# Perceiver stack: the first four weight chunks of the second cross attention are asked for ahead of the rotation table

## The diff under test

SyncE asks for the two chunks of D1's first region and the first two of its second region before it waits for `x_ready` and asks for the rotation table and the first context. The second region's loop then runs from its third chunk on. GpSimd waits for the table after the splits of the second region's first six chunks, ahead of the first step on the context, and no longer ahead of D1's first chunk.

```diff
             for region in REGIONS:
-                if region[1] == starts["D1"]:
-
+                if region[1] == starts["D1"] + 2:
+
+                    stage, n0, at0, widths, reps = region
+                    run_region(sp, (stage, n0, at0, widths, 1), load)
                     sp.wait_ge(x_ready, 4 * 3)
                     sp.dma_start(rope_k[:, :, :, :], rope_k_in.rearrange("a p k d -> p a k d")).then_inc(tables_in, 16)
                     sp.dma_start(kv[:, :, :], ctx_in[0]).then_inc(ctx_loaded, 16)
+                    region = (stage, n0 + len(widths), at0 + P * sum(widths), widths, reps - 1)
...
                 _, n0, at0, widths, reps = region
-                if n0 == starts["D1"]:
-                    pool.wait_ge(tables_in, 16)
                 if reps == 1:
                     run_region(pool, region, split)
                 else:
...
                                           3 if part < 4 else 2), split)
+                        if part == 0:
+                            pool.wait_ge(tables_in, 16)
                         next(steps)
```

## The computation

```python
x = x + _L0_ffn_ref(_layernorm(x), ...)
x = x + _L1_xattn_ref(_layernorm(x), ctx_512, Wq, w_kc_q, w_kc_kv, W_qr, W_kr, Wo)

def _L1_xattn_ref(hidden_q, kv_c, ...):      # 16 heads
    q_hk = (hidden_q @ Wq.T).reshape(Bv, Sv, H, K)
    q_big = jnp.einsum('bshk,hkq->bshq', q_hk, w_kc_q)
    q_big = _apply_rope(q_big, sin_q[None, :, None, :], cos_q[None, :, None, :])
    kv_r = _apply_rope(kv_c, sin_k[None], cos_k[None])
    q_r = jnp.einsum('bshq,hqr->bhsr', q_big, W_qr)
    k_r = jnp.einsum('bld,hdr->bhlr', kv_r, W_kr)
    attn = jax.nn.softmax(jnp.einsum('bhsr,bhlr->bhsl', q_r, k_r), axis=-1)
    ...
```

## The kernel as it stood

| what | value |
|---|---|
| time, median of 3 | 1566.93 us (1565.11 to 1569.76) |
| profiled execution, its own time | 1566.68 us |
| span in the profile | 1564.9 us |
| TensorE busy | 1428.9 us (91%) |
| VectorE busy | 1046.9 us (67%) |
| GpSimd busy | 701.9 us (45%) |
| chain that ended last, by engine | PE 66%, DVE 18%, ACT 9%, issue 7%, DMA 1% |
| split of a chunk on GpSimd (L605, L608), mean | 954 ns and 2127 ns |
| rotation table, 1664 KB, issue to landing | 6.5 us |
| a context, 832 KB, issue to landing | 4.4 us |

### Profiler output for the unedited kernel

The page is one execution under the profiler, slowest core; times in us unless marked ns, Lnnn a source line. Parts: engine busy times, 40 slices in busy tenths (PEclk is TensorE's granted clock), DMA queues, the critical chain, the costliest instruction groups (busy, mean ns, idle before and its releaser), DMA issues.

```text
span 1564.9 us, 23363 instructions
## 1 busy us (share of the span) xinstructions
PE 1428.9 (91%) x8492; PEld 1152.3 (74%) x8492; DVE 1046.9 (67%) x1510; ACT 633.1 (40%) x1295; POOL 701.9 (45%) x468
## 2 busy tenths in 40 slices
PE   6787789999997999979999999999898988989998
PEld 3555447875884778768999999999776776746886
DVE  4628445664864888857777777777546999933654
ACT  2322242333332332346666666666324545432000
POOL 2233326763872767542144214400363665623664
PEclk9899889997998999989999999999999999987999
DMA  3101112331323322100000000000131212211232
GB/s 126 47 27 55 55 34 68 94 88 34 94 75 119 95 87 91 51 23 23 15 9 22 22 2 21 32 18 1 42 104 42 82 55 67 75 34 54 94 94 68
DMA packets 31034, 87.69 MB, mean 56 GB/s; under 512 B 3424, under 2 KB 3552, under 8 KB 30560
## 3 DMA queue, kind: packets, MB, share of 16 engines
q1 hardware_dynamic: 30944, 86.53, 17.5%
HBM read 85.46 MB, written 1.05 MB: 55 GB/s over the span
## 4 chain that ended last, share of the span: by engine, by line
PE 66%; DVE 18%; ACT 9%; issue 7%; DMA 1%; DVEq 0%; ACTq 0%; SPq 0%
PE psum L770 19%; PE psum L771 18%; PE psum L772 18%; DVE conv_acc L2326 4%; DVE part_max L2210 3%; PE psum L1187 3%; ACT expo L1649 2%; PE psum L997 2%; ACT expo_t L1656 2%; ACT expo L1644 2%; PE psum L803 2%; PE psum L799 1%; DVE expo_t L1847 1%; DVE sq_sum L2439 1%; DVE xn L1847 1%
## 5 line engine op out<-in xcount | busy, mean ns | idle before, releaser
L605 POOL TENSOR_SCALAR wpair<-landing 128x1024 fp32r<-128x1024 f32 (+3 forms) x120 | 114.5, 954 | 462.3 <-PE psum L772 336.8
L608 POOL TENSOR_TENSOR wpair<-landing,wpair 128x1024 fp32r<-128x1024 f32 (+3 forms) x120 | 255.2, 2127 | 10.0
L770 PE MATMUL psum<-xn,wpair 128*128 128x512 f32 x508 | 213.0, 419 | 23.3 <-DVE xn L1847 19.4
L772 PE MATMUL psum<-xn,wpair 128*128 128x512 f32 x508 | 208.5, 410 | 0.0
L771 PE MATMUL psum<-xn,wpair 128*128 128x512 f32 x508 | 208.3, 410 | 0.0
L1847 DVE TENSOR_TENSOR expo_t<-psum,expo_t 128x512 fp32r<-128x512 f32 (+1 forms) x224 | 143.6, 651 | 76.8 <-ACT expo_t L1656 74.8
L1656 ACT CAST expo_t<-psum 128x512 fp32r<-128x512 f32 (+1 forms) x224 | 124.1, 563 | 119.5 <-PE psum L1187 118.6
L770 PEld LDWEIGHTS psum<-xn,wpair 128*128 128x128 f32 x508 | 100.5, 198 | 57.7 <-issue 18.5
L770 PE MATMUL psum<-expo_t,kv_pair 128*128 128x256 f32 (+1 forms) x416 | 133.6, 321 | 4.1 <-DVE expo_t L1847 4.1
L1187 PE MATMUL psum<-const,expo 128*128 128x128 f32 (+1 forms) x832 | 127.9, 273 | 5.0 <-DVE kv_t L1847 4.4
L2210 DVE TENSOR_REDUCE part_max<-psum 128x1 f32<-128x804 f32 x128 | 122.7, 987 | 10.0 <-PE psum L772 8.2
(11 more groups left out here) (299 smaller groups left out, 3418.3 us busy)
## 6 DMA issues: line engine op xcount, KB each, us to landing
landing<-in_weights SPq DMA_DIRECT2D x71, 512.0 KB, 3.5
landing<-in_weights SPq DMA_DIRECT2D x97, 256.0 KB, 2.6
kv<-in_ctx SPq DMA_DIRECT2D x8, 832.0 KB, 4.4
landing<-in_weights SPq DMA_DIRECT2D x16, 384.0 KB, 3.0
landing<-in_weights SPq DMA_DIRECT2D x15, 320.0 KB, 2.9
rope_k<-in_rope_k SPq DMA_DIRECT2D x1, 1664.0 KB, 6.5
const<-in_constants SPq DMA_DIRECT2D x1, 1184.0 KB, 7.4
x<-in_x SPq DMA_DIRECT2D x1, 1024.0 KB, 4.9
```

The source lines that it names most:

```text
L605: pool.tensor_scalar(wpair[:, slot, 0, 0:width], landing[:, slot, 0:width], 1.0, 1.0, ALU.mult, ALU.mult).then_inc(chunk_high, 1)
L608: pool.tensor_tensor(wpair[:, slot, 1, 0:width], landing[:, slot, 0:width], wpair[:, slot, 0, 0:width].bitcast(F32), ALU.subtract).then_in ...
L770: pe.matmul(out, w(0), act(0), start=start, stop=False)
L772: return pe.matmul(out, w(1), act(0), start=False, stop=stop)
```

## Measured

New time over old: 0.9955, so close to no change.

The kernel after takes 1559.4 us (median of 13 executions, 1553.47 to 1563.4) against 1566.86 us before (13 executions). The ratio is 0.9955, with a 95% interval of 0.9943 to 0.9967, so between 5.2 and 8.9 us are gone, 7.1 us in the middle. The profiled execution has a span of 1557.6 us, against 1564.9 us before.

What follows compares the result with a forecast made beforehand. The prediction took the normalization chain ahead of the second cross attention as the bound: 4.5 us from the first head's states, 0.4 to 2 us from the clock, against up to 0.6 us lost; 5.2 us less, 1561.7 us, range 1558.0 to 1564.8.

Steps and rivals of the forecast that it cites:

- The bound: Normalization ahead of the second cross attention: its chain binds; VectorE takes 2.83 us a tile, not 0.69, while GpSimd splits.
- The restart: TensorE after the variance of that normalization: restarts 3.63 us later, at 489.96 us, as at the last normalization.
- The first head's states: Twelve matmuls after the restart, 5.15 us at the half clock, end at 495.1 us instead of 499.6: 4.5 us gained.
- The clock in the second states: TensorE's clock should come back earlier, worth 0.4 to 2 us in the second states.
- The cost on the other side: The 1024-column split still touches the first centring at 481.23 us: up to 0.6 us lost.
- the way to slower: Earlier splits stretch four adds and four centrings from 0.69 to 1.75 us: 8.5 us lost against 4.5 gained, about 1571 us.
- The sum: Whole kernel: 5.2 us less expected, 1561.7 us, range 1558.0 to 1564.8.
- Behind the seam: Heads after the normalization: TensorE paces them, so the gain is kept; the table is needed only near 529 us.
- Early weights as such: Rival in the follow-ups: the heads' weights landed late and landing them early is the gain; no chance given.
- The third and fourth chunk: Rival in a follow-up: all four chunks must land ahead of table and context, else 2 us or more lost; no chance given.

## Looking back

### Why the prediction was right

The main cause of the measured gain (ratio 0.9955, 7.1 us) is that GpSimd's splits of the first two weight chunks no longer run beside VectorE's normalization. When only these splits were put back beside it, with these two chunks still landing early, the kernel took 1565.24 us, ratio 1.0009 (0.9993 to 1.0025) to the kernel before: the whole gain was gone.

- **The bound.** The prediction said that the seam is bound by the norm's chain, where TensorE waits for VectorE, and that VectorE is slow because GpSimd splits at the same time. Right. Before, VectorE's operations of 0.69 us took up to 2.83 us, and three of them (1.75, 1.52 and 2.83 us) ended 0.54 to 0.55 us after a GpSimd instruction. After, all are at 0.68 to 0.69 us. The Trainium skill, "SBUF — State Buffer", section "Who interferes with whom", says that a VectorE instruction with two inputs in SBUF contends with a GpSimd instruction that reads SBUF, and that what they contend for is an exclusive lock. The trace agrees: of the 2.83 us, 2.28 us lay ahead of the end of GpSimd's 2.66 us instruction and 0.55 us behind it.
- **The restart.** The prediction took 3.63 us after the variance from the last normalization of the same kernel, which has no GpSimd work beside it. Measured: 3.63 us.
- **The first head's states.** The prediction was 4.5 us gained: the restart, then twelve matmuls at 0.43 us, 5.15 us, without a stall. From the mean's start to their end the stretch fell from 21.98 to 17.01 us, 4.97 us. The difference is the clock, which was full again before these twelve ended, so that they took 4.64 us.
- **The clock in the second states.** The prediction gave it 0.4 to 2 us. Measured: the stretch from their start to the first queries fell from 5.57 to 4.13 us, 1.44 us. Before, TensorE was at the half clock (1.2 GHz) at the restart, ran three products, stalled for 2.48 us, ran on, and had the full clock (2.4 GHz) only 8.8 us after that, so nearly until the end of the second states. After, the half clock lasted from 0.3 us behind the restart to about 495.0 us, within the first twelve products. In the kernel with both splits put back the stall was there too, and the same stretch took 6.88 us; in the four traces without a stall between the tiles it took 4.12 to 4.13 us. The absence of the stall alone did not bring the clock back within the first twelve products: with the old order of loads and only the second split late there was no stall, and all twelve ran at the half clock (0.63 us each).
- **The cost on the other side.** The prediction took up to 0.6 us for the first centring beside the end of the second split, and named as the way to slower that the adds and centrings would be stretched to 1.75 us. This term was wrong: nothing of it was measured. Adds at 477.76 and 479.17 us ran beside the splits in 0.69 us, and GpSimd's instructions took 0.62 and 1.29 us there; the centrings, which overlapped the second split by only 0.19 us, kept their 2.48 us. Adds and centrings read one operand from PSUM, the normalization reads both from SBUF. The same section of the Trainium skill says that a VectorE instruction with at most one SBUF input does not contend with GpSimd, outside the modes that take both of its ports; the trace agrees, with these 0.69 us.
- **The sum.** 6.41 us in the profile of the seam against 5.2 predicted: 0.5 too little for the clock in the first states, 0.6 for a contention that did not come, and 0.1 in the second states (1.44 us against the 1.3 us that the sum of 5.2 leaves for them).
- **Behind the seam.** The prediction said that the gain is kept, because TensorE paces the heads. Right up to the heads' last wait: from the first queries to there both kernels took 161.3 to 161.4 us. Behind it the profile of the kernel after gained another 1.44 us that was not forecast: its next nine products ran at the full clock (0.40 us for most of them), and most of those of the kernel before at half (0.63 us). Whether that belongs to the change or to chance is open.
- **The rivals.** Early weights as such: ruled out by the kernel with both splits put back, whose seam was 1.3 us longer than before although the first two chunks landed early. The table and the context are asked for some 10 us later there, but GpSimd uses the table only at 528.98 us, and its heads took 161.3 us from the first queries to their last wait, as in the other kernels. The third and fourth chunk: with only the first two ahead the kernel took 1558.97 us, ratio 0.9958, so they add nothing; the third chunk's split waits for TensorE in any case. Transfers beside the normalization, which the prediction did not name: at 181 GB/s after against 98 GB/s before, VectorE was faster, not slower.

Open: with only the second split put back, the profile's seam lost 3.11 us of 6.41, but by the time (ratio 1.0, 0.9984 to 1.0017) at most 2.5 us of the gain were left, and perhaps nothing. Its profile lost another 1.4 us behind the heads' last wait, where most of its next nine products ran at the half clock (0.63 us each) and those of the kernel after at full; one trace does not show that the other executions did the same. The reverse run, the old order of loads with the second split held until the normalization was over, gained 4.28 us in the seam of its profile and 2.8 us by the ratio of the times (0.9982, 0.9963 to 1.0001); its profile lost 3.2 us against the kernel before behind the heads' last wait, again at the half clock. The direction is the same, the size unsure.

### What to carry to other kernels

Where two engines share the work of a stage, look in the timeline for an operation that takes longer than its twin elsewhere, and see whether it ends right behind an instruction of the other engine: then it probably waited for it, and what helped here was to move that work to a stretch where the first engine reads one operand from PSUM. An earlier load helps only if something can use it earlier; here it let GpSimd do its splits under the adds, and the landing alone was worth nothing. A twin of the stage without the contention (here the last normalization) gives the wait that will be left beforehand (3.63 us, met to the hundredth); what the clock gives back comes on top.

### What the runs showed of the hardware that was not expected

- GpSimd's instruction held VectorE off until it was over: 2.83, 1.75 and 1.52 us for operations of 0.69 us, each ending 0.54 to 0.55 us after GpSimd's. One VectorE operation passed between two GpSimd instructions, and GpSimd paid too: its first instruction took 1.00 us beside the normalization and 0.62 us beside the adds.
- VectorE's adds with one operand in PSUM and GpSimd's splits ran side by side, and neither was slower for it: 0.69 us for the adds, as for those ahead of the first split, and 0.62 and 1.29 us for GpSimd.
- A stall of 2.48 us between two groups of matmuls after a restart went with a later return of the full clock, in both traces that have it: 5.57 and 6.88 us for the second states, against 4.12 to 4.13 us in the four without it.
- The same nine matmuls behind the same wait of 2.5 us ran at the full clock in three profiles (0.40 us for most of them) and for the greater part at half in the three others (0.63 us), though the 161.3 to 161.4 us of work ahead of them were the same.
